# Masking a weight tile ahead of a normalisation, and multiplying it ahead of the transposes

## What was changed

TensorE's product of weight tile 1 for batch 0 moves from behind the transposes of batch 1 to in front of them. On VectorE, flags and masking of tile 1 move from behind the norm of batch 1 to between its variance and its norm. No work is added or taken away.

```diff
@@ TensorE @@
             for j in range(NB):
                 nc.tensor.matmul(bank[j][:, :], ident[:, :], X[:, 0, j * BANK:(j + 1) * BANK],
                                  start=False, stop=False)
+            stage2_row_tile(1, 0)
             transposes(1, 4, 1)
-            stage2_row_tile(1, 0)
             pe.wait_ge(fp32_ready, 8)
             stage2_row_tile(0, 1).then_inc(weight_used, 1)
             stage2_row_tile(1, 1).then_inc(weight_used, 1)
@@ VectorE @@
             blocks_on(0)
             mask_weights_0(0, 1, 2, 3)
             residual(4, 1, s12, (conv_used, 2 * KT))
+            masked_tile(1, 0, 1)
             normalise_half(3, 1, 1.0)
-            masked_tile(1, 0, 1)
             x_low(0, SPLIT.start, 8)
             split_tile(2, 0, 2)
             split_tile(3, 0, 3)
```

## What the kernel has to compute

```python
# x: (2, 128, 2048); ctx_4096: (2, 2048, 2048)
x = x + matmul(fake_quant(layernorm(x)), fake_quant(ctx_4096))        # stage 1
# stage 2: the weight is (2048, 2048), zeroed in blocks of 32 x 32 whose mask sums to 0
x = x + einsum('bsk,nk->bsn', layernorm(x), weight * block_mask)
# feed-forward: gate, up and down are ternary, 7168 wide, with a scale for each row
x = x + (silu(h @ gate.T) * (h @ up.T)) @ down.T                      # h = layernorm(x)
```

## Baseline

| what | value |
|---|---|
| time, median of 3 runs | 736.5 us (734.06 to 737.05) |
| time of the profiled execution | 733.85 us |
| its span | 732.1 us |
| TensorE matmuls busy (PE) | 679.9 us, 93% |
| VectorE busy (DVE) | 556.8 us, 76% |
| ScalarE busy (ACT) | 291.7 us, 40% |
| granted TensorE clock, mean | 0.997 of full speed |
| chain that ended last | PE 65%, DVE 15%, ACT 7%, issue 7%, DMA 5% |

### Profiler output for the unedited kernel

One profiled execution on the slowest core, in us unless ns is written; L12 is line 12 of the kernel. 1 busy time (PEld: TensorE's weight loads), 2 busy tenths in 40 slices (PEclk: granted clock), 3 DMA queues, 4 the chain that ended last, 5 costly groups with the idle time before them and its releaser, 6 DMA issues.

```text
span 732.1 us, 11428 instructions
## 1 busy us (share of the span) xinstructions
PE 679.9 (93%) x4640; PEld 489.6 (67%) x4640; DVE 556.8 (76%) x648; ACT 291.7 (40%) x401; POOL 112.6 (15%) x177
## 2 busy tenths in 40 slices
PE   0179799999999999999999999999999999999997
PEld 0134354788768888888888888888886444444443
DVE  1688978999989887776777677767789997585247
ACT  0499986788454323232323232323254232100000
POOL 0000000001302332213221322132010212121200
PEclk9999999999999999999999999999999999999999
DMA  9589998999975999999999999998891999999981
GB/s 362 214 348 421 422 421 342 407 422 398 235 142 90 211 211 201 171 203 164 153 180 195 160 161 174 197 162 147 162 175 30 165 180 167 211 179 237 170 158 57
DMA packets 49962, 161.21 MB, mean 220 GB/s; under 512 B 4216, under 2 KB 4472, under 8 KB 41464
## 3 DMA queue, kind: packets, MB, share of 16 engines
q0 software_dynamic: 38528, 88.09, 66.4%
q1 hardware_dynamic: 11376, 72.41, 24.2%
q10 hardware_dynamic: 8, 0.00, 0.0%
HBM read 246.47 MB, written 2.10 MB: 340 GB/s over the span
## 4 chain that ended last, share of the span: by engine, by line
PE 65%; DVE 15%; ACT 7%; issue 7%; DMA 5%; POOL 0%; DVEq 0%; ACTq 0%; SPq 0%; POOLq 0%
PE bank L545 38%; PE bank L626 17%; PE bank L489 8%; ACT q L707 3%; DMA raw<-in_ctx 2%; DMA ring_odd<-in_up 2%; DMA down_scale<-in_down_s 1%; DVE conv L992 1%; DVE hid_a L1235 1%; DVE stats L922 1%; ACT raw L738 1%; DVE raw L1071 1%; PE bank L431 1%; PE bank L438 1%; DVE ring L1308 1%
## 5 line engine op out<-in xcount | busy, mean ns | idle before, releaser
L545 PE MATMUL bank<-xc,ring 128*128 128x256 f16 x2016 | 222.7, 273 | 0.2 <-DVE quad L1192 0.2
L545 PEld LDWEIGHTS bank<-xc,ring 128*128 128x128 f16 x2016 | 197.2, 98 | 23.8 <-issue 1.1
L545 PE MATMUL bank<-xc,ring_odd 128*128 128x256 f16 x1024 | 113.9, 273 | 0.8 <-ACT quad L859 0.8
L545 PEld LDWEIGHTS bank<-xc,ring_odd 128*128 128x128 f16 x1024 | 100.1, 98 | 12.7 <-issue 1.1
L438 PE MATMUL bank<-conv,xt 128*128 128x512 f16 x256 | 59.3, 393 | 14.3 <-DVE conv L992 14.3
L707 ACT ACTIVATE q<-raw,small 128x2048 uint8<-128x2048 f32 x32 | 64.4, 2085 | 1.8 <-DMA raw<-in_ctx 1.6
L438 PEld LDWEIGHTS bank<-conv,xt 128*128 128x128 f16 (+1 forms) x256 | 25.7, 101 | 47.1 <-issue 20.4
L399 POOL DMA_DIRECT2D ring<-in_down x56 | 29.7, 531 | 164.6 <-PE bank L626 143.2
L360 POOL DMA_DIRECT2D ring<-in_gate x28 | 20.3, 725 | 216.6 <-ACT raw L738 105.3
L626 PE MATMUL bank<-ring,hid_a 128*128 128x512 f16 x224 | 49.1, 379 | 0.8 <-DVE ring L1308 0.8
L626 PE MATMUL bank<-ring,hid_c 128*128 128x512 f16 x224 | 49.7, 379 | 0.0
(11 more groups left out here) (138 smaller groups left out, 949.0 us busy)
## 6 DMA issues: line engine op xcount, KB each, us to landing
raw<-in_ctx SPq DMA_DIRECT2D x32, 1024.0 KB, 12.9
ring<-in_down POOLq DMA_DIRECT2D x56, 512.0 KB, 7.7
raw<-in_mask_t SPq DMA_DIRECT2D x16, 1024.0 KB, 12.5
raw<-in_w_t SPq DMA_DIRECT2D x15, 1024.0 KB, 10.2
ring<-in_gate POOLq DMA_DIRECT2D x28, 512.0 KB, 11.0
ring<-in_up POOLq DMA_DIRECT2D x28, 512.0 KB, 14.0
ring_odd<-in_gate POOLq DMA_DIRECT2D x26, 512.0 KB, 11.0
ring_odd<-in_up POOLq DMA_DIRECT2D x26, 512.0 KB, 13.2
```

The source lines that it names most:

```text
L545: last = nc.tensor.matmul(to[:, g * 2 * P:(g + 1) * 2 * P], w_block(n, x, p)[:, g, k, :], xc[:, c, k, :, :].rearrange("p h r -> p (h r)"), ...
```

## Timing with the edit

The edit hardly moved the run time (+0.48%).

| | before | changed |
|---|---|---|
| median of 9 runs each | 734.77 us (733.77 to 737.05) | 738.72 us (737.18 to 740.19) |
| ratio to before, 95% interval | | 1.0048 (1.0032 to 1.0064) |
| profiled execution, its span | 733.85, 732.1 us | 739.89, 738.1 us |

The changed kernel is slower by 0.48%, which is 3.5 us with an interval of 2.4 to 4.7. The medians differ by 3.95 us.

The account below looks back on a forecast made before the run. The prediction took the ScalarE and VectorE route from the norm to TensorE's gapless 57.41 us of matmuls at 141.52 us as the bound. With 0 saved and 3.0 to 3.2 us added, it forecast 739.5 us, range 736.4 to 742.0.

Parts of the forecast that it names:

- Norm late by 2.7 us: On VectorE, the 2.87 us mask block placed ahead of batch 1's norm makes the norm begin 2.7 us later.
- TensorE's product in the place of the transposes, copies 3.2 us late: Eight matmuls fill 117.9 to 121.4 us on TensorE; ScalarE's four copies end at about 123.95, not 120.75: 3.2 us later.
- Perhaps 0.2 us won back behind the copies, where gaps between instructions shrink: Behind ScalarE's copies, the gapless stretch starts some 3.2 us later, perhaps 0.2 less where issue gaps shrink.
- TensorE waits 0.6 us for the copies: In TensorE's own order, it waits about 0.6 us for the copies that the batch 0 product used to cover.
- The strongest way to no loss: ScalarE's delay is absorbed in slack before 141.52 us; only TensorE's own 0.6 us remains, giving 737.1 us.
- the product ahead of the transposes gains TensorE little: Tile 1's first half is masked at about 117.85 us, nearly when the transposes began (117.76), so TensorE gains little.

## Review

### Why the prediction was right

The forecast was 739.5 us, a loss of about 3.0 to 3.2, most likely inside 0.5%. Measured was 738.72 us, a ratio of 1.0048 (1.0032 to 1.0064) or 3.5 us (2.4 to 4.7), and 3.1 us (2.1 to 4.2) in a repetition.

**The main cause.** VectorE masks weight tile 1 ahead of batch 1's norm, and TensorE multiplies it ahead of the transposes, for 3.70 us. The transposes then wait for that product: with VectorE's order changed alone they started 0.59 us after the norm's first quarter began (L940, at 120.53), and in the changed kernel, where it began at 121.51, they started at 123.22, some 1.1 us later than that would give. The end hangs on the transposes: ScalarE's copies of them, its rounding and its mask sums, and VectorE's low parts of the split weights decide when TensorE starts a stretch of 57.41 us that has no gap. Counted from the end of the variance, the copies start 3.27 us later and that stretch 3.30 us later. After the start of the stretch, 590.6 us of span remained before the change, and 591.4 and 590.6 in two profiles with it. Nothing is given back.

**Norm late by 2.7 us.** Measured 2.47. The forecast added the mask block from its start to its end; in the rows VectorE's next instruction starts about 0.1 us before the block has ended, and the block starts 0.06 us after the variance's last line and not 0.13. The norm isn't what the transposes waited for last, so this error did not enter the sum.

**TensorE's product in the place of the transposes, copies 3.2 us late.** Measured 3.70 us for the product, and 3.27 us for the copies. The prediction had seen the point: with only the first half of the tile masked, TensorE can start at about the time at which the transposes used to.

**Perhaps 0.2 us won back behind the copies, where gaps between instructions shrink.** No such gain: 3.27 us at the copies became 3.30 at the stretch.

**TensorE waits 0.6 us for the copies.** Measured 0.84. It costs nothing by itself, since TensorE then waits again for the low parts of the split weights, 0.75 us ahead of tile 2 and 1.64 us ahead of tile 4.

**The strongest way to no loss: ScalarE's delay is absorbed and TensorE's own order alone counts.** Refuted by two runs. With TensorE's product moved and VectorE's order left as it was, where that view gives 3.0 us, the kernel lost 7.1 us (6.0 to 8.2). With the full change and, besides it, tile 2's mask sum and masking moved from behind the copies into idle time, TensorE's program being that of the change, the loss shrank from 3.1 to 1.3 us (0.4 to 2.1) and the stretch started 2.08 us sooner.

**The level.** The forecast added 3.0 us to a median of 736.5. Over more runs the median before was 734.77, 1.7 us lower, while the step came out at 3.5 us by the ratio and at 3.95 by the medians. That the forecast stood only 0.8 us high is in part luck: the start was too high and the step, if anything, too small.

**What the prediction did not see.** It judged that the product ahead of the transposes gains TensorE little. That holds, but what the product does gain is the clock. With VectorE's masking moved and TensorE's order left as it was, the kernel lost 4.1 us (3.0 to 5.3), its stretch 3.49 us late; TensorE then idled 4.15 us, and the 16 transposes took 3.37 us instead of 1.99 at a granted clock of 0.54. In the full change TensorE waited 1.56 us, and its clock stayed at 1.00. So the product in the gap holds up the transposes but keeps the clock, and the two come out nearly even (3.30 us against 3.49; the times, 3.5 or 3.1 against 4.1, don't tell them apart). The delays of the two halves alone, 3.49 and 7.04 us, add up to 10.5; the pair's is 3.3, since with TensorE's product moved alone it waits for a mask that VectorE makes only behind the norm.

### What to carry to other kernels

Work moved in front of a hand-over can cost nearly its whole length (here a product of 3.70 us delayed the copies by 3.27) when the receiving chain, and not the busiest engine, starts the next long stretch; here TensorE was busy 93% of the span, and yet the delay of the copies counted one for one. Count such delays from an instant that both traces share and look for the stretch that has no waits: what was late at its start was late at the end here. Ask also how far the route can be shortened before the busiest engine's own order takes over: here it waited 0.17 us at that place before the change, so the same route would have had next to nothing to give. When one half of a paired reordering is costed alone, add what the idle TensorE loses in clock, or the sum comes out short.

### What the runs showed of the hardware

The granted clock fell behind short gaps. After matmuls without a gap from 109.94 to 116.98 us and an idle time of 4.15 us (only VectorE's masking moved) it stood at 0.54 over the next 3.2 us of work, then again at 1.00; after the like and an idle time of 3.59 us (only TensorE's product moved) it was 0.68 over the next 5.3 us. Behind gaps of 1.56 us (the changed kernel), 1.81 us (its repetition) and 1.23 us (the kernel before) it stayed at 1.00. The lower of the two levels is 1.2 GHz, half of 2.4, and the stretches hold it as 0.50 for 2 to 3 us. The 16 transposes took 3.37 us against 1.99, and eight float32 matmul instructions 5.40 against 3.70. It isn't a matter of single executions: the mean granted clock over the span was 0.996 to 0.998 or 0.990 to 0.991 in the 17 runs of the kernel before, and 0.993 to 0.995 or 0.988 in all 11 runs of the two kernels with the long gaps. The Trainium skill, in "TensorE: Matmul & The Clock Gate", section "What's actually happening", says that the gate knows just these two states and goes to the lower one when the array has been idle; the traces agree, with averages between the two levels where a stretch holds both. No run here filled such a gap with matmuls that do nothing else. The changed kernel comes nearest to it: there the moved product fills the gap, and the same transposes took 1.91 us at 1.00. That the clock alone accounts for the slower ones is read from these rows and not tried by itself.
